# The last up columns of each expert are shared between the last gate tile and a tile of high beside low weights

**Trace summary.** The page is one execution under the profiler, slowest core; times in us unless marked ns, Lnnn a source line. Parts: engine busy times, 40 slices in busy tenths (PEclk is TensorE's granted clock), DMA queues, the critical chain, the costliest instruction groups (busy, mean ns, idle before and its releaser), DMA issues.

```text
span 1954.0 us, 36954 instructions
## 1 busy us (share of the span) xinstructions
PE 1810.4 (93%) x14704; PEld 1459.2 (75%) x14704; DVE 1156.2 (59%) x1812; ACT 643.0 (33%) x1380; POOL 266.2 (14%) x236
## 2 busy tenths in 40 slices
PE   4878886999995999999999999999999999999997
PEld 4767774788884777777878777777778787777775
DVE  4667664677765435565565564755645655646565
ACT  4545542212212324332242332423332322324331
POOL 1444443434331000000000000000000000000000
PEclk8889887899997999999999999999999999999999
DMA  4111120100002003030030020120300200300011
GB/s 148 50 47 51 43 68 17 56 12 21 11 0 87 7 11 79 14 101 13 7 88 11 7 91 6 36 61 13 81 11 12 84 13 6 91 6 13 7 49 43
DMA packets 49803, 76.92 MB, mean 39 GB/s; under 512 B 7873, under 2 KB 26433, under 8 KB 48961
## 3 DMA queue, kind: packets, MB, share of 16 engines
q1 hardware_dynamic: 49728, 75.88, 13.1%
HBM read 69.04 MB, written 6.82 MB: 39 GB/s over the span
## 4 chain that ended last, share of the span: by engine, by line
PE 58%; DVE 6%; issue 2%; ACT 1%; DVEq 0%; POOLq 0%; POOL 0%
PE pair L1811 10%; PE pair L1813 10%; PE pair L1812 10%; PE y_ps L1811 3%; PE y_ps L1813 3%; PE y_ps L1812 3%; PE pair L1933 2%; PE pair L1934 2%; PE qa_ps L1811 2%; PE qa_ps L1813 2%; PE qa_ps L1812 2%; PE qd_ps L1987 1%; PE qd_ps L1988 1%; PE qa_ps L1825 1%; PE qd_ps L1811 1%
## 5 line engine op out<-in xcount | busy, mean ns | idle before, releaser
L1811 PE MATMUL pair<-XH,GUH 128*128 128x512 f32 (+1 forms) x960 | 376.2, 392 | 0.0
L1813 PE MATMUL pair<-XH,GUL 128*128 128x512 f32 (+1 forms) x960 | 375.4, 391 | 0.0
L1812 PE MATMUL pair<-XL,GUH 128*128 128x512 f32 (+1 forms) x960 | 374.6, 390 | 0.0
L1725 DVE TENSOR_TENSOR h<-pair,sg 128x512 f32<-128x512 f32 (+1 forms) x120 | 82.8, 690 | 383.0 <-ACT sg L1497 382.9
L1497 ACT ACTIVATE sg<-pair 128x512 f32<-128x512 f32 (+1 forms) x120 | 71.6, 597 | 501.0 <-PE pair L1934 406.3
L1813 PEld LDWEIGHTS pair<-XH,GUL 128*128 128x128 f32 (+1 forms) x960 | 171.7, 179 | 47.8
L1812 PEld LDWEIGHTS pair<-XL,GUH 128*128 128x128 f32 (+1 forms) x960 | 171.9, 179 | 47.1
L1811 PEld LDWEIGHTS pair<-XH,GUH 128*128 128x128 f32 (+1 forms) x960 | 171.6, 179 | 47.0
L1399 POOL TENSOR_TENSOR qb_raw<-qb_raw,qb_scale 128x704 f32<-128x704 f32 x8 | 13.9, 1735 | 1043.2 <-DMA qb_scale<-in_gu_scale 1043.2
L366 ACT ACTIVATE p<-scores_ps,nm 128x128 f32<-128x128 f32 (+1 forms) x256 | 104.0, 432 | 102.7 <-DVE nm L451 102.7
L1547 DVE TENSOR_TENSOR HL<-h,HH 128x512 fp32r<-128x512 f32 (+1 forms) x120 | 83.0, 691 | 83.8 <-ACT HH L1409 83.8
(11 more groups left out here) (314 smaller groups left out, 3803.6 us busy)
## 6 DMA issues: line engine op xcount, KB each, us to landing
gu_raw<-in_gu SPq DMA_DIRECT2D x20, 512.0 KB, 4.1
wrep<-soft_f SPq DMA_DIRECT2D x64, 128.0 KB
dw_raw<-in_dw SPq DMA_DIRECT2D x10, 512.0 KB, 3.9
xT_raw<-in_xT SPq DMA_DIRECT2D x8, 512.0 KB, 4.1
x_raw<-in_x SPq DMA_DIRECT2D x8, 512.0 KB, 3.7
VR<-v_rows SPq DMA_DIRECT2D x32, 128.0 KB, 2.5
out<-xtok SPq DMA_DIRECT2D x4, 1024.0 KB, 4.2
gu_raw<-in_gu SPq DMA_DIRECT2D x10, 384.0 KB, 3.1
```

The costliest lines, as they stand in the source:

```text
L1725: nc.vector.tensor_tensor(h[0:M, b, :], pair[b][1][0:M, :], sg[0:M, b, :], ALU.mult).then_inc(h_rdy, 1)
L1811: mm(out, wh, xh, start=first, stop=False)
L1812: mm(out, wh, xl, start=False, stop=False)
L1813: return mm(out, wl, xh, start=False, stop=last)
```

**Old kernel.**

| what | value |
| --- | --- |
| measured, median of 3 runs | 1959.8 us (1953.53 to 1960.65) |
| the profiled execution | 1955.77 us, its span 1954.0 us |
| granted clock, mean over the span | 0.964 |
| PE busy | 1810.4 us (93%), 14704 products |
| PE weight loads busy | 1459.2 us (75%) |
| DVE busy | 1156.2 us (59%) |
| ACT busy | 643.0 us (33%) |
| POOL busy | 266.2 us (14%) |

**Task.**

```python
B, S, H, I, E, F, K, R, TOPK = (8, 256, 512, 352, 64, 8, 8, 8, 6)   # 2048 tokens
def _fused_linear(x, W, qa, qb, scale, w):
    out = x @ W.T
    a = jnp.einsum('th,krh->tkr', x, qa)
    b = jnp.einsum('tkr,khr->tkh', a, qb)
    mix = jnp.einsum('tkh,tk->th', b, w)
    return out + scale[None, :] * mix

scores = jax.nn.softmax(x @ gate_weight.T, axis=-1)
topk_w, topk_idx = jax.lax.top_k(scores, TOPK)
# ... soft[:, f, :] and scalar[:, f] follow from the picked scores
def expert(muW, gW, gqa, gqb, gs, uW, uqa, uqb, us, dW, dqa, dqb, ds, w):
    xe = x + w @ muW.T
    gate = jax.nn.silu(_fused_linear(xe, gW, gqa, gqb, gs, w))
    up = _fused_linear(xe, uW, uqa, uqb, us, w)
    return _fused_linear(gate * up, dW, dqa, dqb, ds, w)
outs = jax.vmap(expert, in_axes=(0,) * 13 + (1,))(...)
y = jnp.einsum('fth,tf->th', outs, scalar)
sh = jax.nn.silu(x @ sh_gate_W.T) * (x @ sh_up_W.T) @ sh_down_W.T
return y + sh
```

**Patch.** The up columns of the third tile are 96. In the new layout the first weights of that tile are 96 gate columns and the last 32 up columns, 128 in all, times high and low as before. The other 64 up columns stand as high parts in 64 columns beside their low parts in 64 more: one product with XH gives high by high in the low 64 partitions of the bank and low by high in the other 64, and a product of the 64 high columns with XL adds the third term. Two parts of the bank are then added on VectorE with a copy by ScalarE between. This tile is made first in each block (`MADE`). Its low-rank products take `low` split as SH and SL for the first bank and U2 for the second. The router's gate weights stand as high beside low in one tile too, and the logits' turn adds both halves. Loads, the layout of the inputs, and the order of the down products follow; the loads of qb are cut in parts, and qb_raw is set to zero once.

```diff
+MADE = (2, 0, 1)
+UW = 64
+GUW = [2 * KC * P] * NI
+GUW[MADE.index(NI - 1)] = 2 * KC * LT
...
-        GUH = [sb(f"GUH{j}", [P, KC, 2, M], F32R) for j, M in enumerate(ITILES)]
-        GUL = [sb(f"GUL{j}", [P, KC, 2, M], F32R) for j, M in enumerate(ITILES)]
+
+        GUH = [sb(f"GUH{n}", [P, KC, 2 * P], F32R) for n in range(NI)]
+        GUL = [sb(f"GUL{n}", [P, KC, P if j == NI - 1 else 2 * P], F32R) for n, j in enumerate(MADE)]
...
+                        copy(SH[:], low[:]).then_inc(gu2_hi, 1)
+                        copy(U2[KR:P, :], low[KR:P, :]).then_inc(gu2_hi, 1)
                         copy(G2[0:KR, :], low[0:KR, :]).then_inc(gu2_hi, 1)
-                        copy(U2[KR:P, :], low[KR:P, :]).then_inc(gu2_hi, 1)
...
-                    for j, M in enumerate(ITILES):
-                        b = slot(tb, j)
+                    for j, tile in enumerate(MADE):
+                        b, M = slot(tb, j), ITILES[tile]
                         act.wait_ge(gu_done, NI * s + j + 1)
-                        nc.scalar.activation(sg[0:M, b, :], pair[b][0][0:M, :], ACT.Silu).then_inc(silu_rdy, 1)
+                        if tile < NI - 1:
+                            nc.scalar.activation(sg[:, b, :], pair[b][0][:], ACT.Silu).then_inc(silu_rdy, 1)
+                        else:
+                            nc.scalar.activation(sg[0:UW, b, :], pair[b][0][0:UW, :], ACT.Silu)
+                            nc.scalar.activation(sg[LT:P, b, :], pair[b][0][UW:LT, :], ACT.Silu)
+                            after(act, hl_rdy, NI * s + j - 1)
+                            copy(h[0:UW, b, :], pair[b][1][UW:2 * UW, :]).then_inc(silu_rdy, 1)
                         act.wait_ge(h_rdy, NI * s + j + 1)
-                        copy(HH[0:M, j, :], h[0:M, b, :]).then_inc(hh_rdy, 1)
+                        copy(HH[0:M, tile, :], h[0:M, b, :]).then_inc(hh_rdy, 1)
...
-                sub(GUL[j][:], gu_raw[j][:], GUH[j][:].bitcast(F32)).then_inc(w_gu, 1)
+                if MADE[j] < NI - 1:
+                    sub(GUL[j][:], gu_raw[j][:], GUH[j][:].bitcast(F32)).then_inc(w_gu, 1)
+                else:
+                    sub(GUL[j][:], gu_raw[j][:, :, 0:P], GUH[j][:, :, 0:P].bitcast(F32))
+                    sub(GUH[j][:, :, P + UW:2 * P], gu_raw[j][:, :, P:P + UW], GUH[j][:, :, P:P + UW].bitcast(F32)).then_inc(w_gu, 1)
...
-                        dve.wait_ge(gu2_hi, 2 * n + 1)
+                        dve.wait_ge(gu2_hi, 3 * n + 1)
+                        sub(SL[:], low[:], SH[:].bitcast(F32)).then_inc(gu2_rdy, 1)
+                        dve.wait_ge(gu2_hi, 3 * n + 2)
+                        sub(U2[0:KR, :], low[KR:P, :], U2[KR:P, :].bitcast(F32)).then_inc(gu2_rdy, 1)
+                        dve.wait_ge(gu2_hi, 3 * n + 3)
                         sub(G2[KR:P, :], low[0:KR, :], G2[0:KR, :].bitcast(F32)).then_inc(gu2_rdy, 1)
-                        dve.wait_ge(gu2_hi, 2 * n + 2)
-                        sub(U2[0:KR, :], low[KR:P, :], U2[KR:P, :].bitcast(F32)).then_inc(gu2_rdy, 1)
...
-                        nc.vector.tensor_tensor(h[0:M, b, :], pair[b][1][0:M, :], sg[0:M, b, :], ALU.mult).then_inc(h_rdy, 1)
+                        if tile < NI - 1:
+                            nc.vector.tensor_tensor(h[:, b, :], pair[b][1][:], sg[:, b, :], ALU.mult).then_inc(h_rdy, 1)
+                        else:
+                            nc.vector.tensor_tensor(h[0:UW, b, :], pair[b][1][0:UW, :], h[0:UW, b, :], ALU.add).then_inc(tail_sum, 1)
+                            nc.vector.tensor_tensor(h[UW:LT, b, :], pair[b][0][LT:P, :], sg[LT:P, b, :], ALU.mult)
+                            dve.wait_ge(tail_sum, s + 1)
+                            nc.vector.tensor_tensor(h[0:UW, b, :], h[0:UW, b, :], sg[0:UW, b, :], ALU.mult).then_inc(h_rdy, 1)
                         dve.wait_ge(hh_rdy, NI * s + j + 1)
-                        sub(HL[0:M, j, :], h[0:M, b, :], HH[0:M, j, :].bitcast(F32)).then_inc(hl_rdy, 1)
+                        sub(HL[0:M, tile, :], h[0:M, b, :], HH[0:M, tile, :].bitcast(F32)).then_inc(hl_rdy, 1)
...
-                        sub(QBL[:], qb_raw[:], QBH[:].bitcast(F32)).then_inc(w_qb, 1)
+                        sub(QBL[:], qb_raw[:, 0:2 * I - UW], QBH[:, 0:2 * I - UW].bitcast(F32))
+                        sub(QBH[:, 2 * I:], qb_raw[:, 2 * I - UW:], QBH[:, 2 * I - UW:2 * I].bitcast(F32)).then_inc(w_qb, 1)
...
-                    for n, (w, x) in enumerate(((GH, XH), (GH, XL), (GL, XH), (GL, XL))):
-                        last = mm(qa_ps[0:E, :], w[:, k, :], x[:, k, :], start=(k == 0 and n == 0), stop=(k == KC - 1 and n == 3))
+                    for x in (XH, XL):
+                        last = mm(qa_ps[:], GHL[:, k, :], x[:, k, :], start=k == 0 and x is XH, stop=k == KC - 1 and x is XL)
...
-                    last = nc.tensor.transpose(qd_ps[:, i * E:(i + 1) * E], lgT[:, i * P:(i + 1) * P], ident[0:E, 0:E])
+                    last = mm(qd_ps[:, i * E:(i + 1) * E], lgT[:, i * P:(i + 1) * P], both[:], start=True, stop=True)
...
                         pe.wait_ge(w_gu, NI * e + j + 1)
-                        for c in range(2):
+                        if tile < NI - 1:
+                            for c in range(2):
+                                cols = slice(c * P, (c + 1) * P)
+                                for k in range(KC):
+                                    last = three(pair[b][c][:], GUH[j][:, k, cols], GUL[j][:, k, cols],
+                                                 XH[:, k, :], XL[:, k, :], k == 0, k == KC - 1 and not routed)
+                            if routed:
+                                if j == 0:
+                                    pe.wait_ge(w_qb, f + 1)
+                                pe.wait_ge(gu2_rdy, 3 * n + 3)
+                                for c, S2 in ((0, G2), (1, U2)):
+                                    cols = slice((2 * tile + c) * P, (2 * tile + c + 1) * P)
+                                    mm(pair[b][c][:], QBH[:, cols], S2[:], start=False, stop=False)
+                                    last = mm(pair[b][c][:], QBL[:, cols], S2[:], start=False, stop=True)
+                        else:
                             for k in range(KC):
-                                last = three(pair[b][c][0:M, :], GUH[j][:, k, c, :], GUL[j][:, k, c, :],
+                                last = three(pair[b][0][:], GUH[j][:, k, 0:P], GUL[j][:, k, :],
                                              XH[:, k, :], XL[:, k, :], k == 0, k == KC - 1 and not routed)
-                        if routed:
-                            if j == 0:
-                                pe.wait_ge(w_qb, f + 1)
-                                pe.wait_ge(gu2_rdy, 2 * n + 2)
-                            cols = slice(j * P, j * P + M)
-                            for c, S2 in ((0, G2), (1, U2)):
-                                mm(pair[b][c][0:M, :], QBH[:, c, cols], S2[:], start=False, stop=False)
-                                last = mm(pair[b][c][0:M, :], QBL[:, c, cols], S2[:], start=False, stop=True)
+                            for k in range(KC):
+
+                                if k > 0:
+                                    mm(pair[b][1][0:UW, :], GUH[j][:, k, P:P + UW], XL[:, k, :], start=False, stop=False)
+                                last = mm(pair[b][1][:], GUH[j][:, k, P:2 * P], XH[:, k, :], start=k == 0,
+                                          stop=k == KC - 1 and not routed)
+                                if k == 0:
+                                    mm(pair[b][1][0:UW, :], GUH[j][:, k, P:P + UW], XL[:, k, :], start=False, stop=False)
+                            if routed:
+                                if j == 0:
+                                    pe.wait_ge(w_qb, f + 1)
+                                pe.wait_ge(gu2_rdy, 3 * n + 2)
+                                cols = slice(4 * P, 5 * P)
+                                mm(pair[b][0][:], QBH[:, cols], SH[:], start=False, stop=False)
+                                mm(pair[b][0][:], QBL[:, cols], SH[:], start=False, stop=False)
+                                mm(pair[b][0][:], QBH[:, cols], SL[:], start=False, stop=True)
+                                last = mm(pair[b][1][:], QBH[:, 2 * I - UW:], U2[:], start=False, stop=True)
...
-                    down(0, (0, 1), True)
                     if routed:
+                        down(0, (0,), True)
                         down(1, (0,), True)
+                        down(2, (0,), True)
                         pe.wait_ge(w_qd, f + 1)
                         after(pe, qd_read, n)
                         if mixed_next:
                             pe.wait_ge(xe_rdy, KC * (n + 1) + KC)
                         elif isinstance(n, int) and n == 0:
                             pe.wait_ge(flat_rdy, 2)
-                        for j, M in enumerate(ITILES):
-                            pe.wait_ge(hl_rdy, NI * s + j + 1)
```

(79 more changed lines are left out.)

4 lines of the change are left out of this document (1 added, 3 removed).

**Outcome.** The changed kernel takes 1941.63 us (median of 20 runs, 1938.76 to 1957.17), the kernel before 1956.11 us (median of 20, 1952.41 to 1961.89): 14.5 us less by the medians. The forecast was 1927 us with a range of 1914 to 1941. Seven of the twenty runs lie between 1948.8 and 1957.2 us and thirteen between 1938.8 and 1944.3. The seven have the lowest mean granted clocks of TensorE, 0.950 to 0.955, and the thirteen 0.957 to 0.964.

The account below looks back on a forecast made before the run. TensorE was taken to bound the kernel where the change acts. From 1959.8 us, less 43.5 for removed products, plus 1 for the logits' turns and 10 for the wait for U2, came 1927 us, range 1914 to 1941.

Parts of the forecast that it names:

- The products removed: TensorE, 96-column tile and router gate: 160 and 32 fewer products, 192 x 0.227 = 43.5 us saved.
- The narrow products: TensorE: a product of the 96-column tile or 64-column gate shows about 390 ns, so narrow weights save nothing.
- The longer wait for U2: First block of each expert: TensorE arrives 0.9 us earlier, VectorE splits about 0.4 us more; 10 us given back.
- the longer chain of the tail tile: Two more passes each on ScalarE and VectorE, about 4.5 us, fit in the next tile's 6.3 us; no loss.
- The prediction's own counter-case: Tail tile's five steps behind VectorE's routing or row sums delay tiles over 1.1 us in 40 blocks: 1965 us; slower 0.02.
- VectorE has room, 55% busy: Blocks other than an expert's first: VectorE, 55% busy, has room for the added work; no loss entered.

**Why the prediction was wrong: the chain's buffer was checked, VectorE's queue behind it was not.**

The main cause: the change gives the third tile, with the shared columns, four more short passes between TensorE's result and the tile's product h: on ScalarE a second silu and a copy of the upper half of the bank, on VectorE an addition and a second part of the product. They push later work of VectorE past the time at which TensorE needs it. With those passes alone taken out, and every product of TensorE kept, the kernel took 1928.6 us instead of 1941.6, against 1956.1 before. So about 13 of the 18 us between the forecast gain of 33 and the measured 14.5 lie there (15 by the means).

- The products removed were priced right. 192 products at 0.227 us were put at 43.5 us (the product is 43.6). The blocks of a routed expert that follow its first went from 33.53 to 32.63 us, 0.90 for four products. The two shared experts with the router have 64 fewer, which is 14.5 us; with the extra passes left out they went from 236.0 to 220.8, 15.2. The narrow products do cost as much as wide ones: a product with 64 weight columns starts 0.23 us before the next, as one with 128. The Trainium skill, "TensorE: Matmul & The Clock Gate", section "Wait — 56ns, not 53.3ns?", gives 215.7 ns from start to start for 512 columns at full clock and 426.7 at half; this trace shows 227 at a granted clock of 1.00, 11 ns more, and the slow stretches 0.43 us, which agrees.
- The longer wait for U2, the part of the low-rank input that VectorE makes late in an expert's first block, was right. It was put at 10 us more, since TensorE comes 0.9 us earlier to it and VectorE has 0.4 us more to split; it went from 9.1 to 19.2 us over eight experts. In the second routed expert TensorE comes 0.9 us earlier after the block's start, and U2 is ready 0.3 later. What it costs in all was shown by issuing 12 products of the second tile ahead of it: the kernel took 1920.8 us, 20.8 less, somewhat more than the wait itself. It was treated as an unavoidable loss, though; it was one of order.
- The step that failed is the one that priced the longer chain of the tail tile at nothing: it "has the whole next tile, 28 products or 6.3 us, before its buffer is needed", and "about 4.5 us fits". That is true, and no wait for the buffer is in the trace. But the buffer was the only deadline looked at. VectorE runs in a fixed order, and behind the chain stand the router's steps in the two shared experts and the layer norm in the last one, and behind these the next tile's h. HL is the low part of h, which the down products take. In the second block of the last expert before the change, the second tile's HL was ready 22.5 us after the block began and TensorE came for it at 23.6, so the room was 1.1 us. After it, TensorE comes at 22.0: 0.9 us earlier by the four products and 0.7 by the three down products that used to stand ahead, since the down products still begin with the tile of columns 0 to 127 and that is now the second made (no run begins them with the tile made first). HL is ready at 24.3, 1.9 later (1.2 more on ScalarE and 1.4 on VectorE, less the 0.9 by which the first tile's result comes sooner, is 1.7 of it). So 1.6 + 1.9 - 1.1 = 2.4, and the wait is 2.35. With the norm's statistics moved ahead of the chain, into 3.8 us in which VectorE waited for ScalarE, the last expert took 145.8 us instead of 153.4. In the shared experts the same shows as 5.6 us of waits for the router's results and 0.9 for HL; without the extra passes both are gone. The prediction's own counter-case did name VectorE's routing and sums as what could hold the tiles up, but priced it for all 40 blocks or none; it was seven places in the shared experts and the last one, by 0.9 to 2.4 us each. Its 1965 us doesn't add up either: 1927 and the 43.5 given back are 1971.
- The average misled. "VectorE has room, 55% busy" was read from a stretch of routed experts, where it is true and no wait for HL or the router arose. Those losses were in the first two experts and in the last.
- A term that was missing: TensorE's clock. Stretches of some 7 products at half pace follow some of the waits. After the logits' first products there are three of them in the changed kernel's trace (20 products, about 4 us), each behind a wait of 2.3 to 2.6 us; with the norm in two parts there are five in the first blocks alone, 1.6 us each, and that kernel's seven routed experts took 938.4 us instead of 931.9, against the 7.6 it had gained in the last one. Before, with waits for U2 of 0.8 to 1.3 us, no routed block had one, and the shared experts had one of 8 products, behind a wait of 1.4 us. The Trainium skill, on the same page, section "What's actually happening", says that "the default state is throttled, and activity releases the throttle"; the traces agree in that each such stretch after the logits follows a wait of TensorE.
- The attention stage. The changed kernel's trace reaches the first logits product at 627.8 us, the one before at 622.8. The change leaves that stage's products alone, and its time varies: the four variants of the changed kernel reached it at 628.2 (no extra passes), 621.2 (norm in two parts), 627.5 (tail tile second) and 626.4 us (products ahead of the wait). The granted clock over the first 200 us was 0.90 before, 0.85 in the changed kernel and 0.89 where it came at 621.2. Whether the change has a part in it is open: four of its five traces are 3.6 to 5.4 us later than the one trace before, and the fifth is 1.6 earlier. The difference of medians, 14.5 us, is 2.6 more than that of the spans.
- The base. The forecast started from 1959.8 us, the median of three runs; that of twenty is 1956.1. From there the same sum gives 1923, so the starting point hid 4 us of the miss in time.

Open: whether the seven runs of the changed kernel at 1949 to 1957 us are those with a half-pace stretch in every first block (8 x 1.6 = 13 us would be enough for most of it) was not traced. Their mean granted clocks, 0.950 to 0.955 against 0.957 to 0.964 in the other thirteen, show that TensorE had less clock in them, and not where. The kernel that has no wait for U2 had four runs within 3.2 us of one another, which fits but doesn't show it.

What became of the 43.5 us, in the two profiled executions: 10.1 to the wait for U2, 12.1 to the waits for HL and the router, about 2.4 to products at half pace (20 where there were 8, at 0.2 each), and 5.0 in the attention stage, whose tie to the change is not shown. 43.5 - 29.6 = 13.9, and the spans differ by 11.9; the last 2 us are not assigned.

**What to carry to other kernels.**

When a change adds passes to a chain, look up every piece of work that stands behind the chain in the same engine's program order, in every kind of block, and compare its ready time with the time at which the bounding engine comes for it; here the room was 1.1 us on an engine that is 59% busy. A change that shortens or reorders the bounding engine's work moves its deadlines forward: the added passes and the earlier deadline add up. Where the bounding engine waits at one known place, first look for products that can be issued ahead of the wait: here that gave more (20.8 us) than the change itself (14.5).

**What the runs showed of the hardware.**

- A pass of VectorE over 32 partitions by 512 elements takes 0.70 us and one over 128 takes 0.69, and ScalarE's silu over 64 or 32 partitions 0.59 against 0.60 for 128. Cutting such a pass by partitions saved nothing here and cost a whole pass. The Trainium skill, "VectorE: DVE Perf Modes", section "Why `tensor_reduce` can't reduce along partition axis", says that each of the 128 lanes is an independent pipeline along the free dimension; the durations agree.
- Waits of TensorE of 2.0 to 2.6 us are followed by products at half pace in some blocks and not in others of the same trace, with the same wait at the same place: in one of eight first blocks of the changed kernel, in one of eight without the extra passes, in five of eight with the norm in two parts and in three of eight with the tail tile second (waits of 1.8 to 2.3 us). When the fall comes differs too: with the norm in two parts the half pace begins with the first product after the wait in two blocks, and 2.0 to 2.1 us later in three.
